# Natural row order for the adjacency loads of a graph-attention kernel, and one store per block at its end

## The diff under test

A row number of a middle pair was split as (n h l e o r) and is now (n h e l o r), so that in each transfer partition 4e + l holds row 4(4e + l) of its half, in rising order. The first two and last two pairs (`at_end`) take blocks of 512 rows, of which pair v of a block takes the rows with v in the split (u s a v r): partition 32s + a holds rows of one rising sequence over all 128 partitions. The selection matrices become plain slices of the identity; a second set, `sel_ends`, serves the end pairs, so that the spread of `s1` splits one of its matmuls. The last pair's halves are stored by one transfer each on SyncE, where each was four, the last of them from SyncE, ScalarE and GpSimd. The loops of SyncE and GpSimd leave out the end pairs, which stand unrolled. On VectorE `first_edges(1)` moves behind `scaled_factors(3)` and `low(2)`.

```diff
--- before.py
+++ after.py
@@ -73,10 +73,13 @@
     GP = G // XP
     f32, f16, u32 = dt.float32, dt.float16, dt.uint32
 
-    x_tiles = x.rearrange("(n h l e o r) f -> n h o e l r f", h=2, l=4, e=8, o=2, r=2)
+    x_tiles = x.rearrange("(n h e l o r) f -> n h o e l r f", h=2, l=4, e=8, o=2, r=2)
     x_quarters = x.rearrange("(g i p m) f -> g p i m f", g=NQ, p=P, m=GP)
-    out_tiles = out.rearrange("(n h l e o r) f -> n h o e l r f", h=2, l=4, e=8, o=2, r=2)
-    adj_view = adj.rearrange("(n h l e o r) (g c) -> g r h o n e l c", h=2, l=4, e=8, o=2, r=2, g=NQ)
+    x_ends = x.rearrange("(u s a v r) f -> u v s a r f", s=NS, a=32, v=2, r=2)
+    out_ends = out.rearrange("(u p v r) f -> u v p r f", p=P, v=2, r=2)
+    adj_ends = adj.rearrange("(u s a v r) (g c) -> g r s u v a c", s=NS, a=32, v=2, r=2, g=NQ)
+    out_tiles = out.rearrange("(n h e l o r) f -> n h o e l r f", h=2, l=4, e=8, o=2, r=2)
+    adj_view = adj.rearrange("(n h e l o r) (g c) -> g r h o n e l c", h=2, l=4, e=8, o=2, r=2, g=NQ)
 
     ctx = ExitStack()
     with ctx:
@@ -150,6 +153,7 @@
         UVR = len(uv32)
         fallback, y, ymin, yexp, positive, xres, result = [
             hn[:, i // 2, 2 * (i % 2):2 * (i % 2) + 2, :] for i in range(7)]
+        sel_ends = minus[:, 1, 0:2 * P].bitcast(f32).rearrange("p (e q a) -> p e q a", e=2, q=NQ)
         early = uv_flat[:, low_start - N:low_start].bitcast(f32)
         sel = early[:, 0:NQ * P].rearrange("p (g q a) -> p g q a", g=NQ, q=NQ)
         ln = early[:, NQ * P:NQ * P + 8 * NB].rearrange("p (i b) -> p i b", b=NB)
@@ -240,7 +244,6 @@
         xres_landed = sem("xres_landed")
         result_ready = sem("result_ready")
         result_stored = sem("result_stored")
-        result_stored_pool = sem("result_stored_pool")
 
         FINISH_STEPS, HALF_STEPS = 9, 8
         POOL_GROUPS = (1, 3, 5, 7, 9, 11, 13, 15)
@@ -261,38 +264,42 @@
 
             return q // 2 if isinstance(n, int) and n == 0 else q % NH
 
+        def at_end(n):
+
+            return isinstance(n, int) and (n < 2 or n >= NI - 2)
+
         def load_first(eng, q):
 
             for s in range(NS):
                 for g in range(NQ):
                     eng.dma_start(raw_slot[q][32 * g:32 * g + 32, s, :],
-                                  adj_view[g, q % 2, s // 2, s % 2, 0, :, :, CC * (q // 2):CC * (q // 2 + 1)])\
+                                  adj_ends[g, q % 2, s, 0, 0, :, CC * (q // 2):CC * (q // 2 + 1)])\
                         .then_inc(adj_landed[q], 16)
 
         def load_rows(eng, n, q, landed):
 
             for s in range(2):
                 for g in (0, 2, 1, 3):
-                    eng.dma_start(raw_rows[q][32 * g:32 * g + 32, s, :],
-                                  adj_view[g, q // 2, q % 2, s, n, :, :, :]).then_inc(landed, 16)
+                    rows = adj_ends[g, q // 2, 2 * (q % 2) + s, n // 2, n % 2, :, :] if at_end(n) \
+                        else adj_view[g, q // 2, q % 2, s, n, :, :, :]
+                    eng.dma_start(raw_rows[q][32 * g:32 * g + 32, s, :], rows).then_inc(landed, 16)
 
         def load_xres(eng, n):
 
             for s in range(NS):
-                eng.dma_start(xres[32 * s:32 * s + 32, :, :], x_tiles[n, s // 2, s % 2, :, :, :, :])\
-                    .then_inc(xres_landed, 16)
+                rows = x_ends[n // 2, n % 2, s, :, :, :] if at_end(n) else x_tiles[n, s // 2, s % 2, :, :, :, :]
+                eng.dma_start(xres[32 * s:32 * s + 32, :, :], rows).then_inc(xres_landed, 16)
 
         def store_result(eng, n):
 
             for s in range(NS):
-                eng.dma_start(out_tiles[n, s // 2, s % 2, :, :, :, :], result[32 * s:32 * s + 32, :, :])\
-                    .then_inc(result_stored, 16)
-
-        def store_half(eng, par, parts, stored):
-
-            for s in parts:
-                eng.dma_start(out_tiles[NI - 1, s // 2, s % 2, :, :, par, :], result[32 * s:32 * s + 32, par, :])\
-                    .then_inc(stored, 16)
+                rows = out_ends[n // 2, n % 2, 32 * s:32 * s + 32, :, :] if at_end(n) \
+                    else out_tiles[n, s // 2, s % 2, :, :, :, :]
+                eng.dma_start(rows, result[32 * s:32 * s + 32, :, :]).then_inc(result_stored, 16)
+
+        def store_half(eng, par):
+
+            eng.dma_start(out_ends[NI // 2 - 1, 1, :, par, :], result[:, par, :]).then_inc(result_stored, 16)
 
         def load_x(eng, i, quarters, landed):
 
@@ -378,19 +385,22 @@
             sp.wait_ge(low_pool, lows_pool(G - 1))
             sp.wait_ge(low_dve, lows_dve(G - 1))
             load_xres(sp, 0)
-            with sp.Fori(2, NI) as n:
+            def move(n):
+
                 sp.wait_ge(result_ready, n - 1)
                 store_result(sp, n - 2)
                 load_xres(sp, n - 1)
-            sp.wait_ge(result_ready, NI - 1)
-            store_result(sp, NI - 2)
-            load_xres(sp, NI - 1)
-            sp.wait_ge(result_ready, NI)
-            store_half(sp, 0, range(NS), result_stored)
-            sp.wait_ge(result_ready, NI + 1)
-            store_half(sp, 1, (0, 1), result_stored)
-            sp.wait_ge(result_stored, 16 * NS * (NI + 1) - 16)
-            sp.wait_ge(result_stored_pool, 16)
+
+            move(2)
+            move(3)
+            with sp.Fori(4, NI - 1) as n:
+                move(n)
+            move(NI - 1)
+            move(NI)
+            for par in range(2):
+                sp.wait_ge(result_ready, NI + par)
+                store_half(sp, par)
+            sp.wait_ge(result_stored, 16 * NS * (NI - 1) + 32)
 
 
         @block.gpsimd
@@ -403,9 +413,10 @@
 
             for g in range(NQ):
                 for q in range(NQ):
-                    pool.tensor_copy(sel[:, g, q, :].rearrange("p (e l) -> p e l", l=4),
-                                     ident[:, 32 * g:32 * g + 32].rearrange("p (l e) -> p e l", l=4))\
+                    pool.tensor_copy(sel[:, g, q, :], ident[:, 32 * g:32 * g + 32])\
                         .then_inc(ident_ready, 1)
+                    if g in (0, NQ - 1):
+                        pool.tensor_copy(sel_ends[:, g // 2, q, :], ident[:, 32 * g:32 * g + 32]).then_inc(ident_ready, 1)
 
 
             pool.tensor_scalar(minus_ident, ident[:, :], -1.0, None, ALU.mult).then_inc(ident_ready, 1)
@@ -440,11 +451,12 @@
                 for w in range(1 if gr in LOW_DVE else 2):
                     pool.wait_ge(high_ready, 2 * gr + w + 1)
                     low_part(pool, gr, w).then_inc(low_pool, 1)
-            with pool.Fori(2, NI) as n:
+            with pool.Fori(2, NI - 2) as n:
                 for q in range(CH):
                     refill(n, q)
-            pool.wait_ge(result_ready, NI + 1)
-            store_half(pool, 1, (3,), result_stored_pool)
+            for n in range(NI - 2, NI):
+                for q in range(CH):
+                    refill(n, q)
 
 
         @block.scalar
@@ -671,8 +683,6 @@
             last_exponential(0)
             scale_plus(NI - 1, 1)
             last_exponential(1)
-            act.wait_ge(result_ready, NI + 1)
-            store_half(act, 1, (2,), result_stored)
 
 
         @block.vector
@@ -990,9 +1000,9 @@
             s1_copy((1, 2, 3))
             scaled_factors(2)
             low(1)
-            first_edges(1)
             scaled_factors(3)
             low(2)
+            first_edges(1)
             dve.wait_ge(mean_mm, 1)
             dve.tensor_scalar(mean_h[:, :], mean_ps, h_bound[:, :], 1.0 / FP16_TOP, ALU.mult, ALU.mult).then_inc(mean_step, 1)
             codes(0, 1)
@@ -1091,18 +1101,26 @@
                 pe.wait_ge(s_turned_parts, parts[-1] + 1)
                 if parts[0]:
                     pe.wait_ge(s2max_ready, 1)
-                pe.wait_ge(ident_ready, 2 + NQ * NQ)
-                turned_parts = s1_turned[:, 4 * NS * parts[0]:4 * NS * (parts[-1] + 1)]
+                pe.wait_ge(ident_ready, 2 + NQ * (NQ + 2))
                 for g in range(NQ):
-                    ins = pe.matmul(by_quarter(s1b_ps, parts)[:, g, :], sel[:, g, :, :].rearrange("p q a -> p (q a)"),
-                                    turned_parts.rearrange("p (t s r) -> p t r s", s=NS, r=2), start=True, stop=True)
+                    end = (0, None, None, XP - 1)[g]
+                    plain = [i for i in parts if i != end]
+                    if plain:
+                        ins = pe.matmul(by_quarter(s1b_ps, plain)[:, g, :], sel[:, g, :, :].rearrange("p q a -> p (q a)"),
+                                        s1_turned[:, 4 * NS * plain[0]:4 * NS * (plain[-1] + 1)]
+                                        .rearrange("p (t s r) -> p t r s", s=NS, r=2), start=True, stop=True)
+                    if end in parts:
+                        ins = pe.matmul(by_quarter(s1b_ps, (end,))[:, g, :],
+                                        sel_ends[:, g // 2, :, :].rearrange("p q a -> p (q a)"),
+                                        s1_turned[:, 4 * NS * end:4 * NS * (end + 1)]
```

(3 more changed lines are left out.)

## What the kernel has to compute

```python
# x: 8192 x 128 float32; adj: 8192 x 8192 int32 (0 or 1); W: 128 x 128; a: 256 x 1
def gat(h0, adj, W, a):
    h = h0 @ W
    s1, s2 = h @ a[:128, 0], h @ a[128:, 0]
    e = leaky_relu(s1[:, None] + s2[None, :], negative_slope=0.2)
    attention = softmax(where(adj > 0, e, -9e15), axis=1)
    return elu(attention @ h)

h0 = maximum(layernorm(x), 0)
out = x + gat(h0, adj, W, a)
```

## Baseline

| what | value |
|---|---|
| median of 3 runs | 982.24 us (982.04 to 982.52) |
| the profiled execution | 982.38 us |
| its span from first to last instruction | 980.7 us |
| mean granted TensorE clock | 0.993 |
| busy: PE, PEld, DVE, ACT, POOL | 942.9, 831.8, 872.5, 636.0, 722.5 us |
| DMA rate over the span | 287 GB/s |
| DMA rate in the first five of 40 slices | 261, 182, 194, 221, 346 GB/s |
| DMA busy share in these slices, in tenths | 7, 4, 4, 5, 9 |
| chain that ended last | PE 81%, issue 6%, DVE 6%, DMA 3% |

### Profiler output for the unedited kernel

One profiled execution on the slowest core, in us unless ns is written; L12 is line 12 of the kernel. 1 busy time (PEld: TensorE's weight loads), 2 busy tenths in 40 slices (PEclk: granted clock), 3 DMA queues, 4 the chain that ended last, 5 costly groups with the idle time before them and its releaser, 6 DMA issues.

```text
span 980.7 us, 24857 instructions
## 1 busy us (share of the span) xinstructions
PE 942.9 (96%) x8473; PEld 831.8 (85%) x8597; DVE 872.5 (89%) x1185; ACT 636.0 (65%) x806; POOL 722.5 (74%) x1044
## 2 busy tenths in 40 slices
PE   4888999999999999999999999999999999999996
PEld 3576888888888888888888888888888888888885
DVE  8999899988898889888988998889889888998893
ACT  6877666677666666776666677666666776666660
POOL 5487689868777897877778868768787877777900
PEclk9999999999999999999999999999999999999998
DMA  7445998879888987887889879888987888889810
GB/s 261 182 194 221 346 343 322 298 257 357 301 297 311 344 300 272 316 325 286 307 320 333 289 254 352 313 293 301 336 312 266 329 316 300 297 305 345 299 62 16
DMA packets 93782, 281.45 MB, mean 287 GB/s; under 512 B 49504, under 2 KB 57920, under 8 KB 62024
## 3 DMA queue, kind: packets, MB, share of 16 engines
q0 software_dynamic: 76832, 251.86, 70.9%
q1 hardware_dynamic: 16896, 29.41, 8.3%
q10 hardware_dynamic: 40, 0.02, 0.0%
HBM read 276.89 MB, written 4.19 MB: 287 GB/s over the span
## 4 chain that ended last, share of the span: by engine, by line
PE 81%; issue 6%; DVE 6%; DMA 3%; SPq 1%; POOL 1%; ACT 0%; POOLq 0%; DVEq 0%; ACTq 0%
PE acc_plus L1158 40%; PE acc_minus L1159 40%; DMA raw<-in_adj_dram 3%; DVE plus L834 1%; DVE edge L814 1%; DVE edge L798 1%; DVE code L824 1%; DVE uv L697 1%; DMA uv<-in_x_dram 1%; POOL uv L358 1%; DVE hn_t_high L741 0%; SPq L276 0%; SPq L300 0%; POOL raw L276 0%; DVE hn L976 0%
## 5 line engine op out<-in xcount | busy, mean ns | idle before, releaser
L1158 PE MATMUL acc_plus<-uv,plus 128*128 128x258 f16 x4096 | 904.2, 273 | 12.6 <-POOL uv L358 5.6
L1159 PE MATMUL acc_minus<-uv,minus 128*128 128x258 f16 x4096 | 904.2, 273 | 0.0
L276 POOL DMA_DIRECT2D raw<-in_adj_dram x960 | 664.7, 713 | 177.3 <-DVE edge L814 133.3
L463 ACT ACTIVATE code<-s2row,s_now 128x1024 int8<-128x1024 f32 x480 | 508.7, 1136 | 64.1 <-DVE plus L834 63.1
L1158 PEld LDWEIGHTS acc_plus<-uv,plus 128*128 128x128 fp8e4 x4096 | 401.2, 98 | 60.9 <-POOL uv L358 6.9
L1159 PEld LDWEIGHTS acc_minus<-uv,minus 128*128 128x128 fp8e4 x4096 | 401.3, 98 | 48.6
L814 DVE TENSOR_SCALAR edge<-raw 128x4096 uint8<-128x4096 int32 x124 | 279.6, 2295 | 11.8 <-issue 9.2
L834 DVE STREAM_TRANSPOSE plus<-code 128x1024 uint32<-128x1024 uint32 x128 | 159.4, 1245 | 54.8 <-PE acc_minus L1159 49.9
L824 DVE SCALAR_TENSOR_TENSOR code<-code,edge 128x1024 uint32<-128x1024 uint32 x128 | 157.8, 1233 | 8.0
L493 ACT ACTIVATE hn<-hn 128x256 f32<-128x256 f32 x31 | 12.9, 417 | 204.5 <-DVE hn L878 204.5
L839 DVE TENSOR_SCALAR minus<-plus 128x1024 uint32<-128x1024 uint32 x128 | 90.6, 707 | 4.4
(11 more groups left out here) (125 smaller groups left out, 287.4 us busy)
## 6 DMA issues: line engine op xcount, KB each, us to landing
raw<-in_adj_dram POOLq DMA_DIRECT2D x960, 256.0 KB, 4.9
raw<-in_adj_dram SPq DMA_DIRECT2D x64, 128.0 KB
raw<-in_adj_dram SPq DMA_DIRECT2D x32, 256.0 KB
uv<-in_x_dram SPq DMA_DIRECT2D x16, 256.0 KB, 4.8
hn<-in_x_dram SPq DMA_DIRECT2D x128, 32.0 KB
out_dram<-hn SPq DMA_DIRECT2D x124, 32.0 KB
out_dram<-hn SPq DMA_DIRECT2D x6, 16.0 KB
w_sb<-in_L_gnn_W_dram SPq DMA_DIRECT2D x1, 64.0 KB, 2.9
```

Of the source, the lines that this page charges most:

```text
L276: eng.dma_start(raw_rows[q][32 * g:32 * g + 32, s, :], adj_view[g, q // 2, q % 2, s, n, :, :, :]).then_inc(landed, 16)
L463: act.activation(code[:, slot, s * CC:(s + 1) * CC], s2row[:, h * CC:(h + 1) * CC], ACT.Sign, bias=bias).then_inc(signs_ready, 1)
L1158: pe.matmul(acc_plus[par][:, 0:2 * R], plus8[slot][:, gr % NT, k, :], uv[:, j, 0:2 * R], **ends)
L1159: ins = pe.matmul(acc_minus[par][:, 0:2 * R], minus8[slot][:, gr % NT, k, :], uv[:, j, UW:UW + 2 * R], **ends)
```

## Expected

The prediction took TensorE as the bound from 125.97 to 971.46 us, with DMA at 0.82. Sum: 982.2 - 2.4 (tail) - 1.0 (VectorE order) - 0.5 (first loads) + 0.1 (extra matmul) = 978.4 us, 8 in 10 between 976.0 and 980.4.

## Measured

The kernel now needs 15.3% more time.

The changed kernel is slower: 1.153 times the time before (95% interval 1.148 to 1.158). Its four runs took 1126.7 to 1177.9 us, and the one profiled here 1141.19 us, against 982.38 us. The ratio leaves out the two longest of the four.

The account below looks back on a forecast made before the run.

Parts of the forecast that it names:

- The step that failed: Loop, 28 middle pairs: new row orders change no matmul and DMA, at 0.82 of its engines, has room; expected gain nothing.
- The slower outcome that the forecast named: Loop's loads over a fifth slower, DMA the bound; loop 1% longer gives about 987 us; chance of slower 0.05.
- The tail: End of kernel: last half's store as one SyncE transfer, last issue ending near 975.4 instead of 978.3 us; gain 2.4 us.
- The head: Ahead of the loop: 1.0 us from VectorE's turned order and 0.5 us from faster loads of the first two pairs.
- the new order on VectorE: Start of kernel: TensorE's 3.0 us wait for a low part behind the next chunk's edges shrinks; counted 1.0 us.
- the faster first loads: First two pairs: plain row order speeds loads, removing VectorE's 2.59 us wait at 106 us; worth 0.5 us of TensorE's waiting.

## Afterwards

### Why the prediction was wrong

The forecast was 978.4 us, a small gain; the kernel took 15% longer. The main cause is the adjacency loads of the loop: they became so slow that DMA, not TensorE, sets the pace. In the loop of the changed kernel the DMA engines are busy without a gap and move 256 GB/s, where about 307 GB/s are needed to keep TensorE fed (8.65 MB for each pair of blocks in 28.2 us). With nothing but these loads of the 28 middle pairs put back to the old order, the changed kernel took 982.5 us, beside 984.3 us for the kernel before.

**What made them slow.** Each load writes 32 rows into 32 partitions. The old order of rows, 8 x 4 with uneven steps, kept two dimensions with 8 entries outermost. Rising rows step evenly and can be joined into a single dimension of 32; that this happened is read from the packets of each transfer, which fell from 80 to 48. The kernel before, with its rows still scattered but split 16 x 2, took 1170.6 us; the changed kernel with rising rows and 8 entries outermost took 981.1 us. So the split decides and the order of the rows does not. How it decides is shown by three runs of the kernel before in which only the order of the transfers changed, for groups 0, 1, 2, 3 of 32 partitions and the quarters of the columns that go into them:

| order read in HBM | order written in SBUF | us | median 8 KB packet |
|---|---|---|---|
| 0, 2, 1, 3 (before) | 0, 2, 1, 3 | 982 | 309 ns |
| 0, 1, 2, 3 | 0, 2, 1, 3 | 984.0 | 309 ns |
| 0, 2, 1, 3 | 0, 1, 2, 3 | 1133.8 | 520 ns |
| 0, 1, 2, 3 | 0, 1, 2, 3 | 1171.9 | 542 ns |
| the changed kernel | 0, 2, 1, 3 | 1141.2 | 512 ns |

For transfers with 8 entries outermost it is shown that the order of writing decides. In the order 0, 1, 2, 3, where groups 0 and 1 lie in partitions 0 to 63 and groups 2 and 3 in 64 to 127, a packet takes 1.7 times as long as in the order 0, 2, 1, 3, where the halves alternate. The reading of it is that the old kernel had two transfers in flight together, one into each half. Only these two orders were tried, so that the halves are the dividing line, and not some other property of the order, is inferred.

That a single dimension of 32 puts one transfer on all 16 engines, so that all of them write into the same half whatever the order of the transfers, is inferred too, as the trace doesn't name a packet's engine. Four figures agree with it. The packets for each transfer fell from 80 to 48, as in the run split 16 x 2, and both kernels are slow (1141.2 and 1170.6 us). In the kernel before, the loads of pair 0 from SyncE kept the DMA engines half busy; their packets of 4 KB took 159 ns, although they go through the groups in the order 0, 1, 2, 3. In the changed kernel the same loads took all of the busy share, and a packet took 264 ns, again 1.7 times as long. And the loads of x, whose outermost dimension of 128 is divided by 16 too but covers both halves, ran at 402 to 406 GB/s.

The Trainium skill, "DMA: Bandwidth & Descriptors", section "Why a DMA increments its semaphore by 16 and not by 1", says that the outermost dimensions of both sides set the number of engines; by that rule it is 8 for 8 x 4 rows into 32 partitions and 16 for 32 rows. The fall from 80 to 48 packets agrees, and so does the busy share of the first loads, which rose from 0.5 to 1.0. "SBUF — State Buffer" of the Trainium skill, section "Door 1: The DMA port swizzle", gives partitions 0 to 63 the same 8 ports, worth about 218 GB/s. The direction agrees with the two write orders above; the rate measured in the kernels above 1100 us, 246 to 260 GB/s, is higher. The measurement decides; an overlap of the end of one transfer with the next into the other half could explain it, which was not tried.

**The size.** A pair needs 8.39 MB of adjacency and 0.26 MB of x and results. At 256 GB/s that is 33.8 us, where TensorE takes 845.49 / 30 = 28.2 us. Thirty pairs give 30 x 5.6 = 168 us, an estimate; the two profiled executions differ by 159 us.

**The step that failed** was the sentence that the new row order changes no matmul and DMA has room, so that the 28 middle pairs bring nothing. It took the busy share of 0.82 and the rate of 297 GB/s as facts about the bytes. They belonged to the access pattern: with the same bytes, the rate of GpSimd's queue while busy fell from 362 to 251 GB/s, to 0.69, and 0.82 / 0.69 = 1.19: DMA now needs 1.19 times the time that TensorE does. The slower outcome that the forecast named, loads over a fifth slower, was this very mechanism, but it was priced at 987 us with a chance of 0.05. That price supposed a loop only 1% longer; at the measured rate it is up to 19% by the same sum. No row that the forecast used came from this access pattern.

One trace had warned. In the kernel before, the loads of the first pairs, issued by SyncE, run flat at 213 GB/s with only half of the DMA busy share. This is its DMA view from 50 to 110 us, in slices of 1.5 us:

```profile
DMA  5454445455455455555455555555558999999999
GB/s 197 164 158 183 183 147 208 180 208 213 208 213 229 208 213 213 218 213 213 208 213 213 213 213 218 213 213 213 218 213 284 251 333 344 209 263 387 336 366 395
```

A share of 0.5 that doesn't rise with a backlog fits half of the engines at work. With plain rows the same first loads filled the engines: from 10 to 57 us the share rose from 0.55 to 1.04, but the rate only from 208 to 270 GB/s, as the row of the changed kernel shows:

```profile
10.00:57.00 47.00, 37.93 (x257) 27.09 (x258) 45.27 (x138) 38.31 (x82) 27.38 (x41) 0.88 1.04 270
```

The forecast saw the slow start and concluded only that plain order would be faster.

**The tail** (one store on SyncE in place of four on three engines) was right in kind and sized too small: 2.4 us forecast, and 5.8 - 2.1 = 3.7 us measured from the finished result to the end. The one transfer on SyncE starts at once, where the last of four left GpSimd 2.8 us after the result.

**The head** was forecast to win 1.0 us by the new order on VectorE and 0.5 us by the faster first loads. It won neither in the traces. VectorE's wait of 2.59 us for a load did go, but TensorE's wait for that mask hardly changed (0.5 us before, 0.4 us with the middle loads on 8 entries). And the reordering on VectorE only moved TensorE's wait. In the changed kernel with the middle loads on 8 entries, from 36 to 125 us:

```profile
PE acc_plus L1176 <- POOL uv L365: 9.1, 5, 3.3
...
PE acc_plus L1176 <- DVE uv L365: 1.0, 1, 1.0
```

The wait for VectorE's low part fell from 4.3 to 1.0 us, and that for GpSimd's rose from 5.6 us, in the same stretch of the kernel before, to 9.1 us. All waits of TensorE in this stretch sum to 12.4 us in the kernel before and to 12.3 us in this run. Why GpSimd's part grew was not tried.

**A term was missing:** the loads of the last two pairs, which became a single dimension of 32 rows too. With only the middle loads put right, TensorE still waited 3.8 us near the end of the kernel, about what the tail wins. So by the traces the rest of the change is worth nothing. By the medians it is worth 0.15% with the old row order in the middle pairs (0.9985, 0.9969 to 1.0000) and 0.4% with rising rows on 8 entries (0.9958, 0.9942 to 0.9974). The second is near the gain of 0.4% that was forecast, but not by the forecast's terms, and its source is open.

### What to carry to other kernels

A DMA share below 1 is room only for the same access pattern: before rewriting one, ask what its outermost dimension becomes once evenly spaced dimensions join, and which partitions the transfers in flight write together. Here 32-partition transfers kept up with TensorE (303 to 316 GB/s in the loop) only with 8 entries outermost and neighbouring transfers in different halves of the partitions. When a loop's loads are near the limit, divide the bytes of an iteration by the worst rate the trace shows (here 213 GB/s, from the first loads) before calling the loop safe. That is a warning and not a forecast: by it, 8.65 MB take 40.6 us a pair, and the old loop ran in 28.2 us.

### What the runs showed of the hardware

- The order in which four 256 KB loads are issued to groups of 32 partitions is worth 15% or more: 984.0 us for 0, 2, 1, 3 and 1133.8 and 1171.9 us for 0, 1, 2, 3, with the same packets. It held with 8 entries outermost and the DMA engines fully busy; at half of the busy share the order 0, 1, 2, 3 had fast packets (159 ns for 4 KB).
- In the kernels above 1100 us the engines show as fully busy (share 1.01 to 1.03) at 246 to 260 GB/s; the busy share doesn't tell a useful engine from one that is held up. Mean time of a packet, or bytes by busy time, does.
- Fewer small packets are no gain in themselves: 48 for each transfer came with 1141.2 us, and 80 with 982.4 us.
